# Masked key sums turned round: a tuned attention layer on eight Trainium2 cores

## The chip, the cores and the metric

The kernel runs on all 8 cores of one Trainium2 chip, each core on its own 2 of the 16 batches. The metric is the device time of the slowest core in microseconds. The profile shows one execution on the slowest core.

## The reference

Per batch: 512 rows of width 384, 12 heads of width 32, an additive matrix `adj` of 512x512, then the residual and a layer norm.

```python
q = (x @ Wq.T).reshape(B, N, NUM_HEADS, HEAD)
k = (x @ Wk.T).reshape(B, N, NUM_HEADS, HEAD)
v = (x @ Wv.T + bv).reshape(B, N, NUM_HEADS, HEAD)
a = einsum('bnhd,bmhd->bhnm', q, k) * SCALE + adj[:, None, :, :]
pad_mask = all(a == 0, axis=-1)
a = where(pad_mask[..., None], -inf, a)
a = nan_to_num(softmax(a, axis=-1))
o = einsum('bhnm,bmhd->bnhd', a, v).reshape(B, N, HIDDEN)
return layernorm(x + o @ Wo.T + bo)
```

A row whose scores are all zero must give zeros. The kernel finds such rows by two tests: the row's maximum is zero, and the sum of the row is zero. The sum of a row of scores is the query times the sum of all keys of that head, plus the sum of the `adj` row. The products of queries with the summed keys are what the change is about.

## The kernel before, in words

**Tiling.** A group is 4 heads (128 channels); there are 3 groups in a batch and 2 batches. A unit is one head and one tile of 128 queries against all 512 keys, so a group has 16 units and a core 96. They are numbered s = 0 to 95. For each unit TensorE computes the scores (`scores`, L657), VectorE adds `adj` and takes the maximum (`row_max`, L881), ScalarE takes the exponential (L789) with the sum read out behind it, TensorE transposes the result in four 128x128 matmuls into a turn bank (`turn_p`, L668), and VectorE (`VECTOR_UNITS`) or ScalarE (the others) copies it to `pt` (L1025, L837). There are two turn banks, so the transposes of a unit wait for the copy two units before. Scores run 3 units ahead, maxima and exponentials 2.

**Order.** Every engine has its own order of work, a loop over s with tables for what stands between. On TensorE a step is: scores of s+3, weighted sums that are due (`weigh_v`, L688, at `PV_AT`), the transposes of s, and the chunks that are due. A weighted sum takes 32 columns of V as weights for each of the 4 heads, each in a column group of the array of its own, with the 512 or 256 turned columns moving in float32; each such matmul runs as two passes. A key piece is 8 matmul records.

**Chunks.** `CHUNKS` lists the work that fills TensorE between units, as (steps, kind, index, batch, bank): projections of keys, queries, values and output in three thirds, each third at its own step; the transposes of the reciprocals ("r"); and the key sums ("lin"). They use two banks of PSUM. The first piece of a chunk waits until the chunk before in its bank has been read (`bank_free`); VectorE reads value and output chunks one step after the last third, the low parts of keys and queries likewise, and ScalarE their high parts in the same step.

**Key sums.** When ScalarE rounds a key chunk, it also sums it over the keys, and spreads the sum over four columns with a mask, one column for each head (`k_sum_heads`, L806). `linear_sums` (L592) then takes each of four 128x128 query tiles as weights and moves these 4 columns. VectorE copies the 128x16 result into `lin` (L914), and GpSimd's `spread` or, for the last half group, VectorE's `last_live` reads it. The sums of the first group stand at the start, those of the others in `CHUNKS` at 7, 21, 30, 42 and 68.

**Loading.** Keys and queries are restacked by DMAs on SyncE's queue once their chunk is split (`stack`); they gate the scores of the group. The second batch's input is split by GpSimd (`x_parts`, L439, L441).

Of the kernel before, what the change touches and what calls it, by code (L numbers as in the profile page):

```python
# [28 lines left out]
P = 128  # L29
# [24 lines left out]
KQ_SLOTS = 2  # L54
STACK_SLOTS = 2
PT_SLOTS = 3
SCORE_BANKS = 3
TURN_BANKS = 2

# [11 lines left out]
def columns(t):  # L71
# [12 lines left out]
    ((0,), 'v', 0, 0, 1),  # L84
    ((2, 2, 3), 'v', 1, 0, 0),
    ((4, 5, 6), 'v', 2, 0, 1),
    ((7,), 'lin', 1, 0, 0),
    ((8, 10, 11), 'v', 3, 0, 1),
    ((9, 11, 15), 'k', 2, 0, 0),
    ((13, 13, 16), 'q', 2, 0, 1),  # L90
    ((21,), 'lin', 2, 0, 0),
    ((20,), 'r', 0, 0, 1),
    ((23, 24, 26), 'k', 0, 1, 0),
    ((25, 27, 28), 'q', 0, 1, 1),
    ((31, 32, 36), 'k', 1, 1, 1),
    ((30,), 'lin', 0, 1, 0),
    ((33,), 'r', 1, 0, 0),
    ((37, 39, 40), 'q', 1, 1, 1),
    ((42,), 'lin', 1, 1, 0),
    ((42, 44, 47), 'k', 2, 1, 1),  # L100
    ((43, 45, 50), 'v', 0, 1, 0),
    ((52,), 'r', 2, 0, 0),
    ((51, 53, 54), 'v', 1, 1, 1),
    ((55, 56, 61), 'v', 3, 1, 0),
    ((57, 58, 60), 'v', 2, 1, 1),
    ((62, 62, 63), 'q', 2, 1, 1),
    ((68,), 'r', 0, 1, 1),
    ((68,), 'lin', 2, 1, 0),
    ((72, 72, 74), 'o', 0, 0, 0),
    ((74, 76, 77), 'o', 1, 0, 1),  # L110
    ((77, 79, 80), 'o', 2, 0, 0),
    ((83,), 'r', 1, 1, 1),
# [56 lines left out]
def done_chunks(step):  # L169

    return [chunk for chunk in CHUNKS if chunk[0][-1] == step]
# [10 lines left out]
def wait(engine, semaphore, count):  # L182

    if count > 0:
        engine.wait_ge(semaphore, count)


def build(nc, x_t, x, adj, w0, w1, w2, w3, w4, w5, w6, w7, bv, bo, out):
    weights = (w0, w1, w2, w3, w4, w5, w6, w7)
    with ExitStack() as ctx:  # L190
        def sb(name, shape, dt=F32):
            return ctx.enter_context(nc.sbuf_tensor(name, shape, dt))
# [5 lines left out]
            return ctx.enter_context(nc.semaphore(name))  # L198

        ident = sb("ident", [P, P])  # L200
        head_mask = sb("head_mask", [P, A])
        warm = sb("warm", [P, N], BF16)
        bv_rows, bo_rows = sb("bv_rows", [P, D]), sb("bo_rows", [P, D])
        w_hi, w_lo = sb("w_hi", [P, 4, G, D], F32R), sb("w_lo", [P, 4, G, D], F32R)
# [10 lines left out]
        ot_hi, ot_lo = sb("ot_hi", [P, G, N], F32R), sb("ot_lo", [P, G, N], F32R)  # L215
        neg_max, row_sum = sb("neg_max", [P, TOTAL]), sb("row_sum", [P, TOTAL])
        k_sum = sb("k_sum", [P, G])
        k_sum_heads = sb("k_sum_heads", [P, A], F32R)
        lin = sb("lin", [P, TOTAL])
        adj_sum = sb("adj_sum", [P, B, NT])  # L220
        max_zero, live = sb("max_zero", [P, UNITS_G]), sb("live", [P, UNITS_G])
        recip, recip_live = sb("recip", [P, UNITS_G]), sb("recip_live", [P, UNITS_G])
# [86 lines left out]

        def heads(ap):  # L310
            return ap.rearrange("p (h a n) -> p h a n", a=A, n=PER_HALF)

        def adj_sum_heads(i):

# [97 lines left out]
        def _(pool):  # L412
# [36 lines left out]
            def spread(i):  # L449


                b, g, halves = sums[i]
                own, of_all = sum_units(i)
                done = 6 * i
                pool.wait_ge(lin_read, G * b + g + 1)
                pool.wait_ge(adj_summed, HALVES * (b + 1))
                wait(pool, stats, done)
                nc.gpsimd.tensor_tensor(heads(live[:, own]), heads(lin[:, of_all]), adj_sum_heads(i), ALU.add).then_inc(stats, 1)
                pool.wait_ge(stats, done + 1)
                nc.gpsimd.tensor_scalar(live[:, own], live[:, own], 0.0, None, ALU.is_equal).then_inc(stats, 1)  # L460
                pool.wait_ge(max_done, of_all.stop)
                nc.gpsimd.tensor_scalar(max_zero[:, own], neg_max[:, of_all], 0.0, -1.0, ALU.is_equal, ALU.mult).then_inc(stats, 1)
                pool.wait_ge(stats, done + 3)
                nc.gpsimd.tensor_tensor(live[:, own], live[:, own], max_zero[:, own], ALU.mult).then_inc(stats, 1)
                pool.wait_ge(stats, done + 4)
                nc.gpsimd.tensor_scalar(live[:, own], live[:, own], 1.0, None, ALU.add).then_inc(stats, 1)
                pool.wait_ge(stats, done + 5)
                pool.wait_ge(recip_made, i + 1)
                nc.gpsimd.tensor_tensor(recip_live[:, own].rearrange("p (h n a) -> p h a n", a=A, n=PER_HALF), heads(recip[:, own]),
                                        heads(live[:, own]), ALU.mult).then_inc(stats, 1)  # L470

                wait(pool, r_done, i)
                pool.wait_ge(stats, done + 6)
                nc.gpsimd.tensor_copy(recip_heads[:, own, :], recip_live[:, own].unsqueeze(2).broadcast_to([P, own.stop - own.start, HD])).then_inc(recip_ready, 1)
# [48 lines left out]
        def _(pe):  # L523
# [62 lines left out]
            def linear_sums(b, g, bank):  # L586

                pe.wait_ge(k_sum_ready, G * b + g + 1)
                pe.wait_ge(kq_hi_ready, 2 * (G * b + g) + 2)
                for t in range(NT):  # L590
                    rows = slice(t * P, (t + 1) * P)
                    last = pe.matmul(bank[:, t * A:(t + 1) * A], qt_hi[:, (G * b + g) % KQ_SLOTS, rows], k_sum_heads[:, :], start=True, stop=True)  # L592
                last.then_inc(lin_done, 1)

            def first_v(bank):
# [141 lines left out]
            for s in range(TOTAL):  # L737
# [3 lines left out]
                    scores(s + SCORES_AHEAD)  # L741
                for i, m in pv_pieces(s):
                    weigh_v(i, m)
                if s < TURN_BANKS:

                    bank_free(FIRST_CHUNKS[first_bank.index(turn_bank[s])] + (0,))
# [5 lines left out]
                        chunk("o", t, B - 1, last_bank[t], range(G - 1))  # L752
                turn_p(s)
                for n, (steps, kind, index, b, own) in enumerate(CHUNKS):
                    if s in steps:
                        if s == steps[0]:
                            bank_free(before_in_bank(own, n))
                        if len(steps) > 1:
                            for piece, at in enumerate(steps):
                                if at == s:  # L760
                                    chunk(kind, index, b, chunk_bank[own], range(piece, piece + 1))
                        else:
                            chunk(kind, index, b, chunk_bank[own])
# [13 lines left out]
        def _(act):  # L777
# [14 lines left out]
            def chunk(kind, index, b, bank):  # L792
                n = G * b + index
                if kind == "k":
# [7 lines left out]
                        act.wait_ge(lin_done, n + 1 - KQ_SLOTS)  # L802
                    nc.scalar.activation(kt_hi[:, n % KQ_SLOTS, :], bank[:, :], ACT.Copy, accum_out=k_sum[:, index:index + 1]).then_inc(kq_hi_ready, 1)  # L803
                    act.wait_ge(kq_hi_ready, 2 * n + 1)
                    wait(act, lin_done, n)
                    nc.scalar.activation(k_sum_heads[:, :], head_mask[:, :], ACT.Copy, scale=k_sum[:, index:index + 1]).then_inc(k_sum_ready, 1)  # L806
                if kind == "q":
                    act.wait_ge(kq_done, 2 * n + 2)
                    nc.scalar.activation(qt_hi[:, n % KQ_SLOTS, :], bank[:, :], ACT.Copy, scale=SCALE).then_inc(kq_hi_ready, 1)
# [64 lines left out]
        def _(dve):  # L874
# [24 lines left out]
            def chunk(kind, index, b, bank):  # L899
# [9 lines left out]
                                                   ALU.mult, ALU.subtract).then_inc(kq_lo_ready, 1)  # L909
                if kind == "lin":  # L910
                    dve.wait_ge(lin_done, G * b + index + 1)
                    first = b * UNITS + index * UNITS_G
                    of_heads = bank[:, 0:UNITS_G].rearrange("p (h n a) -> p h a n", h=HALVES, n=PER_HALF)
                    nc.vector.tensor_copy(heads(lin[:, first:first + UNITS_G]), of_heads).then_inc(lin_read, 1)  # L914
                if kind == "v":
                    dve.wait_ge(bv_loaded, 16)
                    dve.wait_ge(v_done, NT * b + index + 1)
# [46 lines left out]
            def last_live():  # L964
# [3 lines left out]
                dve.wait_ge(adj_summed, HALVES * B)  # L968

                dve.wait_ge(recip_ready, LAST_SUM)  # L970
                nc.vector.tensor_tensor(heads(live[:, own]), heads(lin[:, of_all]), adj_sum_heads(LAST_SUM), ALU.add).then_inc(last_stats, 1)
                dve.wait_ge(max_done, TOTAL)
                nc.vector.tensor_scalar(max_zero[:, own], neg_max[:, of_all], 0.0, -1.0, ALU.is_equal, ALU.mult).then_inc(last_stats, 1)
                dve.wait_ge(last_stats, 2)
# [75 lines left out]
            for s in range(TOTAL):  # L1050
# [4 lines left out]
                if s in RECIP_AT:  # L1055
                    reciprocals(RECIP_AT.index(s))
                for steps, kind, index, b, own in done_chunks(s - VECTOR_READS_AFTER):
                    chunk(kind, index, b, chunk_bank[own])
                if s in DIVIDE_AT:
                    divide_o(DIVIDE_AT.index(s))  # L1060
                if s in VECTOR_UNITS:
# [54 lines left out]
```

## Time and profile before

| what | value |
| --- | --- |
| median of 3 runs | 163.16 us (162.41 to 164.1) |
| the profiled execution, its own time | 161.65 us |
| its span, slowest core | 159.8 us (all cores 159.1 to 159.8) |
| granted TensorE clock, cores | 0.989 to 0.999 |
| TensorE matmul busy | 151.8 us (95%) |
| VectorE busy | 128.4 us (80%) |
| ScalarE busy | 121.0 us (76%) |
| GpSimd busy | 51.6 us (32%) |

The span is from the first to the last instruction of the core; the time of the execution holds some 1.9 us more. Matmuls overlap, so a row's duration is longer than the step from its start to the next start; prices on TensorE are differences of starts.

### The profile page before, as it was taken

The page shows a single profiled execution, that of the slowest core. Times are in us where ns is not written, and L with a number is a line of the kernel's source. Part 1 is how long each engine was busy: PE and PEld are TensorE (multiplying, and loading weights), DVE is VectorE, ACT ScalarE, POOL GpSimd, SP SyncE. Part 2 cuts the span into 40 slices and gives each one's busy share as a digit, 9 for nine tenths or more (in the row PEclk, how much of TensorE's full clock was granted, in tenths as well). Part 3 has the DMA queues.
Part 4 walks back from the last instruction along what each step waited for, and adds up shares of the span by engine and source line. Part 5 has one row for each costly group of instructions (what it writes and reads, how often), then busy time and mean ns, then how long its engine had stood idle before and what let it go on. Part 6 is the DMA issues. An engine that isn't in the chain of part 4 may idle for free.

```text
span 159.8 us, 3480 instructions; the slowest of 8 cores (159.1 to 159.8 us)
## 1 busy us (share of the span) xinstructions
PE 151.8 (95%) x1031; PEld 113.3 (71%) x1031; DVE 128.4 (80%) x332; ACT 121.0 (76%) x293; POOL 51.6 (32%) x92
## 2 busy tenths in 40 slices
PE   7699999999999999999999999999999999999960
PEld 2287879888558888548885869966598846868750
DVE  0466969988989997558798749998799996998793
ACT  3348679898678999949989968986969967896200
POOL 2002405008895682000412004750004880372212
PEclk9999999999999999999999999999999999999997
DMA  4996999995699008296247900007810111001022
GB/s 140 196 296 211 183 252 260 250 206 152 189 201 201 4 0 184 49 242 166 92 139 180 202 10 0 4 2 164 197 32 4 51 49 53 0 2 49 4 98 98
DMA packets 10674, 19.23 MB, mean 120 GB/s; under 512 B 1696, under 2 KB 4768, under 8 KB 10656
## 3 DMA queue, kind: packets, MB, share of 16 engines
q1 hardware_dynamic: 10656, 19.01, 46.8%
q8 instruction: 9, 0.15, 0.4%
q14 instruction: 9, 0.07, 0.2%
HBM read 8.00 MB, written 1.57 MB: 60 GB/s over the span
## 4 chain that ended last, share of the span: by engine, by line
PE 90%; DMA 3%; ACT 2%; DVE 1%; issue 1%; SPq 1%; POOLq 0%; POOL 0%; ACTq 0%
PE turn_bank L668 29%; PE chunk_bank L537 24%; PE o_bank L688 14%; PE score_bank L657 13%; DMA pt<-w 3%; PE score_bank L537 3%; PE chunk_bank L630 2%; PE turn_bank L569 1%; PE score_bank L637 1%; PE chunk_bank L592 1%; PE chunk_bank L569 1%; PE chunk_bank L602 1%; ACT w_hi L781 1%; POOLq L190 0%; DVE kq_parts L908 0%
## 5 line engine op out<-in xcount | busy, mean ns | idle before, releaser
L789 ACT ACTIVATE p_rows<-p_rows,neg_max 128x512 f32<-128x512 f32 x96 | 68.7, 717 | 8.4 <-DVE neg_max L881 8.0
L881 DVE CUSTOM_DVE_ANT_0 p_rows<-score_bank,adj_rows 128x512 f32<-128x512 f32 x94 | 62.6, 682 | 3.1 <-PE score_bank L657 1.8
L668 PEld LDWEIGHTS turn_bank<-ident,p_rows 128*128 128x128 f32 x384 | 45.4, 141 | 20.0 <-ACT p_rows L789 10.2
L668 PE MATMUL turn_bank<-ident,p_rows 128*128 128x128 f32 x384 | 58.8, 276 | 0.0
L837 ACT ACTIVATE pt<-turn_bank 128x512 f32<-128x512 f32 x52 | 30.7, 591 | 10.4 <-PE turn_bank L668 9.4
L657 PE MATMUL score_bank<-kq_stack 96*128 96x512 f32 x88 | 38.3, 435 | 0.0
L1025 DVE COPY pt<-turn_bank 128x512 f32<-128x512 f32 x44 | 30.2, 686 | 6.9 <-PE turn_bank L668 6.5
L688 PE MATMUL o_bank<-pt,v_rows 128*32 128x512 f32 (+1 forms) x224 | 23.5, 537 | 0.0
L789 ACT ACTIVATION_READ_ACCUMULATOR p_rows<-p_rows,neg_max 128x1 f32 x96 | 18.2, 190 | 0.0
L657 PEld LDWEIGHTS score_bank<-kq_stack 96*128 96x128 f32 x88 | 16.6, 189 | 0.9
L480 POOL TENSOR_TENSOR ot_lo<-o_cols,ot_hi 128x512 fp32r<-128x512 f32 x3 | 3.9, 1295 | 31.6 <-ACT ot_hi L828 31.6
L537 PE MATMUL chunk_bank<-xt_hi,w_hi 128*128 128x512 f32 x30 | 13.7, 455 | 0.0
L688 PEld LDWEIGHTS o_bank<-pt,v_rows 128*32 128x32 f32 x224 | 5.8, 109 | 9.7 <-issue 8.8
L537 PE MATMUL chunk_bank<-xt_hi,w_lo 128*128 128x512 f32 x30 | 11.8, 394 | 0.0
L537 PE MATMUL chunk_bank<-xt_lo,w_hi 128*128 128x512 f32 x30 | 11.7, 392 | 0.0
L480 POOL TENSOR_TENSOR xt_lo<-o_cols,xt_hi 128x512 fp32r<-128x512 f32 (+1 forms) x3 | 3.3, 1103 | 24.5 <-ACT xt_hi L828 24.5
L430 POOL TENSOR_TENSOR w_lo<-pt,w_hi 128x384 fp32r<-128x384 f32 (+1 forms) x3 | 4.7, 1571 | 20.0 <-ACT w_hi L781 20.0
L537 PE MATMUL chunk_bank<-w_hi,xt_hi 128*128 128x384 f32 x24 | 9.9, 413 | 0.0
L537 PE MATMUL chunk_bank<-w_lo,xt_hi 128*128 128x384 f32 x24 | 8.1, 338 | 0.0
L537 PE MATMUL chunk_bank<-w_hi,xt_lo 128*128 128x384 f32 x24 | 8.1, 337 | 0.0
L903 DVE TENSOR_TENSOR kq_parts<-chunk_bank,kq_parts 128x512 fp32r<-128x512 f32 x6 | 4.1, 690 | 4.8 <-ACT kq_parts L803 4.7
L881 DVE DVE_READ_ACCUMULATOR2_ANT neg_max<- 128x1 f32 x96 | 8.0, 83 | 0.0
(113 smaller groups left out, 211.6 us busy)
## 6 DMA issues: line engine op xcount, KB each, us to landing
kq_stack<-kq_parts SPq DMA_DIRECT2D x72, 128.0 KB, 2.5
adj_rows<-adj SPq DMA_DIRECT2D x8, 256.0 KB, 4.7
x_cols<-x_t SPq DMA_DIRECT2D x6, 256.0 KB, 4.4
resid<-x SPq DMA_DIRECT2D x2, 768.0 KB, 5.8
out<-resid SPq DMA_DIRECT2D x8, 192.0 KB, 1.9
pt<-w SPq DMA_DIRECT2D x6, 192.0 KB, 6.9
pt<-w SPq DMA_DIRECT2D x1, 576.0 KB, 9.1
resid<-w SPq DMA_DIRECT2D x1, 576.0 KB, 5.6
```

Of the source, the lines that this page charges most:

```text
L430: nc.gpsimd.tensor_tensor(w_lo[:, w, :, cols], w_raw(i), w_hi[:, w, :, cols].bitcast(F32), ALU.subtract).then_inc(w_lo_by_pool, 1)
L480: nc.gpsimd.tensor_tensor(lo[:, g, cols], o_cols[:, cols], hi[:, g, cols].bitcast(F32), ALU.subtract).then_inc(o_lo_ready, 1)
L537: last = pe.matmul(dst, left[i][:, t, left_cols], right[j][:, t, right_cols], start=(t == 0 and i == j), stop=(t == G - 1 and i == 1))
L569: return pe.matmul(bank[:, :], weight(w)[part][:, t, 0:P], x_part[:, t, :], start=(t == 0 and part == 0 and x_part is xt_hi), stop=(t == G ...
L657: pe.matmul(bank_of(u)[:, :], q_stack[:, slot, a, rows], k_stack[:, slot, a, :], start=True, stop=True).then_inc(scores_done, 1)
L668: last = pe.transpose(turn_bank[u % TURN_BANKS][:, m * P:(m + 1) * P], p_rows[:, u % SLOTS, m * P:(m + 1) * P], ident[:, :])
L688: last = pe.matmul(o_bank[a * HD:(a + 1) * HD, sum_cols(i)], v_rows[:, m, head:head + HD], keys, start=(m == 0), stop=(m == NT - 1), tile_ ...
L789: nc.scalar.activation(p_rows[:, u % SLOTS, :], p_rows[:, u % SLOTS, :], ACT.Exp, bias=neg_max[:, column(u):column(u) + 1], scale=-1.0, ac ...
L837: nc.scalar.activation(pt[:, h % PT_SLOTS, a, :, n2 * P:(n2 + 1) * P], turn_bank[u % TURN_BANKS][:, :].rearrange("p (m n) -> p m n", m=NT) ...
L881: nc.vector.tensor_tensor_reduce(p_rows[:, u % SLOTS, :], bank_of(u)[:, :], adj_rows[:, t, :], -1.0, BIG, ALU.add, ALU.min, neg_max[:, col ...
L903: nc.vector.tensor_tensor(kt_lo[:, slot, :], bank[:, :], kt_hi[:, slot, :].bitcast(F32), ALU.subtract).then_inc(kq_lo_ready, 1)
L1025: nc.vector.tensor_copy(pt[:, h % PT_SLOTS, a, :, n2 * P:(n2 + 1) * P], turn_bank[u % TURN_BANKS][:, :].rearrange("p (m n) -> p m n", m=NT ...
```

## The change

The sums' operands change places. The summed keys, spread by the mask over 32 columns (4 in use, 28 zero), become float32 weights of a 128x32 column group; four such matmuls, one for each column group j, move the queries 32j to 32j+31 of every tile, 128 columns each. The result is 128x128 with the sums of 32 queries as rows, and VectorE turns it by 32x32 blocks into `lin`, which now has two slots; `k_sum_heads` has two slots as well. The sums stand directly behind weighted sums of the same step, ahead of the transposes, at 18, 20, 36, 54 and 67; VectorE reads them in the same step instead of the next. The first thirds of five projection chunks stand one to four units sooner (9 to 7, 23 to 21, 31 to 30, 43 to 41, 72 to 68).

```diff
-    ((7,), 'lin', 1, 0, 0),
     ((8, 10, 11), 'v', 3, 0, 1),
-    ((9, 11, 15), 'k', 2, 0, 0),
+    ((7, 11, 15), 'k', 2, 0, 0),
     ((13, 13, 16), 'q', 2, 0, 1),
-    ((21,), 'lin', 2, 0, 0),
+    ((18,), 'lin', 1, 0, 0),
+    ((20,), 'lin', 2, 0, 0),
     ((20,), 'r', 0, 0, 1),
-    ((23, 24, 26), 'k', 0, 1, 0),
+    ((21, 24, 26), 'k', 0, 1, 0),
     ((25, 27, 28), 'q', 0, 1, 1),
-    ((31, 32, 36), 'k', 1, 1, 1),
-    ((30,), 'lin', 0, 1, 0),
+    ((30, 32, 36), 'k', 1, 1, 1),
     ((33,), 'r', 1, 0, 0),
+    ((36,), 'lin', 0, 1, 0),
     ((37, 39, 40), 'q', 1, 1, 1),
-    ((42,), 'lin', 1, 1, 0),
     ((42, 44, 47), 'k', 2, 1, 1),
-    ((43, 45, 50), 'v', 0, 1, 0),
+    ((41, 45, 50), 'v', 0, 1, 0),
     ((52,), 'r', 2, 0, 0),
     ((51, 53, 54), 'v', 1, 1, 1),
+    ((54,), 'lin', 1, 1, 0),
...
+    ((67,), 'lin', 2, 1, 0),
     ((68,), 'r', 0, 1, 1),
-    ((68,), 'lin', 2, 1, 0),
-    ((72, 72, 74), 'o', 0, 0, 0),
+    ((68, 72, 74), 'o', 0, 0, 0),
...
-        head_mask = sb("head_mask", [P, A])
+        head_mask = sb("head_mask", [P, HD])
-        k_sum_heads = sb("k_sum_heads", [P, A], F32R)
-        lin = sb("lin", [P, TOTAL])
+        k_sum_heads = sb("k_sum_heads", [P, KQ_SLOTS, HD])
+        lin = sb("lin", [P, LIN_SLOTS, NT, HD])
...
-                for t in range(NT):
-                    rows = slice(t * P, (t + 1) * P)
-                    last = pe.matmul(bank[:, t * A:(t + 1) * A], qt_hi[:, (G * b + g) % KQ_SLOTS, rows], k_sum_heads[:, :], start=True, stop=True)
+                queries = qt_hi[:, (G * b + g) % KQ_SLOTS, :].bitcast(F32).rearrange("p (t j r) -> p j t r", t=NT, j=A)
+                for j in range(A):
+                    own = slice(HD * j, HD * j + HD)
+                    last = pe.matmul(bank[own, 0:P].rearrange("p (t r) -> p t r", t=NT), k_sum_heads[:, (G * b + g) % KQ_SLOTS], queries[:, j],
+                                     start=True, stop=True, tile_position=(0, HD * j))
                 last.then_inc(lin_done, 1)
...
                 for i, m in pv_pieces(s):
                     weigh_v(i, m)
+                for n, (steps, kind, index, b, own) in enumerate(CHUNKS):
+                    if kind == "lin" and s in steps:
+                        bank_free(before_in_bank(own, n))
+                        chunk(kind, index, b, chunk_bank[own])
...
                 for n, (steps, kind, index, b, own) in enumerate(CHUNKS):
-                    if s in steps:
+                    if kind != "lin" and s in steps:
...
-                    wait(act, lin_done, n)
-                    nc.scalar.activation(k_sum_heads[:, :], head_mask[:, :], ACT.Copy, scale=k_sum[:, index:index + 1]).then_inc(k_sum_ready, 1)
+                    wait(act, lin_done, n + 1 - KQ_SLOTS)
+                    nc.scalar.activation(k_sum_heads[:, n % KQ_SLOTS], head_mask[:, :], ACT.Copy, scale=k_sum[:, index:index + 1]).then_inc(k_sum_ready, 1)
...
-                    first = b * UNITS + index * UNITS_G
-                    of_heads = bank[:, 0:UNITS_G].rearrange("p (h n a) -> p h a n", h=HALVES, n=PER_HALF)
-                    nc.vector.tensor_copy(heads(lin[:, first:first + UNITS_G]), of_heads).then_inc(lin_read, 1)
+                    n = G * b + index
+                    wait(dve, recip_ready, n + 1 - LIN_SLOTS)
+                    nc.vector.transpose(lin[:, n % LIN_SLOTS].rearrange("p t c -> p (t c)"), bank[:, 0:P]).then_inc(lin_read, 1)
...
                 for steps, kind, index, b, own in done_chunks(s - VECTOR_READS_AFTER):
-                    chunk(kind, index, b, chunk_bank[own])
+                    if kind != "lin":
+                        chunk(kind, index, b, chunk_bank[own])
+                for steps, kind, index, b, own in done_chunks(s):
+                    if kind == "lin":
+                        chunk(kind, index, b, chunk_bank[own])
```

## Rows read from the trace of the kernel before

**Rows 1.** Cores: span and mean granted TensorE clock, the slowest.
```profile
core 2: 159.8 us, clock 0.994
```

**Rows 2.** The page: busy time and share (1), chain by engine (4).
```profile
PE 151.8 (95%) x1031; PEld 113.3 (71%) x1031; DVE 128.4 (80%) x332; ACT 121.0 (76%) x293; POOL 51.6 (32%) x92
...
PE 90%; DMA 3%; ACT 2%; DVE 1%; issue 1%; SPq 1%; POOLq 0%; POOL 0%; ACTq 0%
```

**Rows 3.** Timeline of TensorE, transposes of units 21 to 25: start, duration, engine, line.
```profile
47.57 0.60 PE L668 MATMUL turn_bank<-ident,p_rows 128*128 128x128 f32 x4
47.93 0.59 PE L592 MATMUL chunk_bank<-k_sum_heads,kq_parts 128*128 128x4 f32 x4
...
48.69 0.60 PE L668 MATMUL turn_bank<-ident,p_rows 128*128 128x128 f32 x4
...
49.37 0.60 PE L668 MATMUL turn_bank<-ident,p_rows 128*128 128x128 f32 x4
...
50.79 0.60 PE L668 MATMUL turn_bank<-ident,p_rows 128*128 128x128 f32 x4
...
52.15 0.60 PE L668 MATMUL turn_bank<-ident,p_rows 128*128 128x128 f32 x4
```

**Rows 4.** Timeline of all engines, 49 to 51 us: ScalarE's rows.
```profile
49.33 0.60 ACT L837 ACTIVATE pt<-turn_bank 128x512 f32<-128x512 f32 x1
...
49.83 0.71 ACT L789 ACTIVATE p_rows<-p_rows,neg_max 128x512 f32<-128x512 f32 x1
...
50.43 0.19 ACT L789 ACTIVATION_READ_ACCUMULATOR p_rows<-p_rows,neg_max 128x1 f32 x1
```

**Rows 5.** Timeline of all engines, 13 to 15 us.
```profile
13.46 0.69 DVE L908 SCALAR_TENSOR_TENSOR kq_parts<-turn_bank,kq_parts 128x512 fp32r<-128x512 f32 x1 [0.54 <-ACT kq_parts L809]
...
14.21 0.19 PEld L637 LDWEIGHTS score_bank<-kq_parts 32*128 32x128 f32 x3
```

**Rows 6.** Timeline of TensorE: weighted sums and the transposes behind them.
```profile
41.20 1.92 PE L688 MATMUL o_bank<-pt,v_rows 128*32 128x512 f32 x16
43.06 0.66 PE L668 MATMUL turn_bank<-ident,p_rows 128*128 128x128 f32 x4
...
140.03 1.07 PE L688 MATMUL o_bank<-pt,v_rows 128*32 128x256 f32 x16
141.03 0.66 PE L668 MATMUL turn_bank<-ident,p_rows 128*128 128x128 f32 x4
```

**Rows 7.** Groups by line and form: busy us, mean ns | idle before, releaser.
```profile
L668 PEld LDWEIGHTS turn_bank<-ident,p_rows 128*128 128x128 f32 x384 | 45.4, 141 | 20.0 <-ACT p_rows L789 10.2 <-issue 3.3
...
L1025 DVE COPY pt<-turn_bank 128x512 f32<-128x512 f32 x44 | 30.2, 686 | 6.9 <-PE turn_bank L668 6.5
...
L688 PEld LDWEIGHTS o_bank<-pt,v_rows 128*32 128x32 f32 x224 | 5.8, 109 | 9.7 <-issue 8.8
...
L914 DVE COPY lin<-chunk_bank 128x16 f32<-128x16 f32 x5 | 0.8, 159 | 0.0
```

**Rows 8.** Timeline of GpSimd, 42 to 50 us.
```profile
43.22 1.28 POOL L441 TENSOR_TENSOR xt_lo<-x_cols,xt_hi 128x512 fp32r<-128x512 f32 x1
```

**Rows 9.** Timeline of all engines, 27 to 30 us: unit 8.
```profile
28.28 0.55 DVE L918 TENSOR_TENSOR v_rows<-chunk_bank,bv_rows 128x384 f32<-128x384 f32 x1
28.30 0.60 PE L668 MATMUL turn_bank<-ident,p_rows 128*128 128x128 f32 x4
...
28.89 0.44 PE L537 MATMUL chunk_bank<-w_hi,xt_hi 128*128 128x384 f32 x1
```

**Rows 10.** Timeline of all engines, 58 to 60 us: unit 30.
```profile
58.29 0.69 DVE L908 SCALAR_TENSOR_TENSOR kq_parts<-chunk_bank,kq_parts 128x512 fp32r<-128x512 f32 x1
...
58.31 0.60 PE L668 MATMUL turn_bank<-ident,p_rows 128*128 128x128 f32 x4
```

**Rows 11.** Timeline of all engines, 117 to 120 us: unit 74.
```profile
117.99 0.72 ACT L789 ACTIVATE p_rows<-p_rows,neg_max 128x512 f32<-128x512 f32 x1 [0.17 <-DVE neg_max L881]
...
118.98 0.60 PE L668 MATMUL turn_bank<-ident,p_rows 128*128 128x128 f32 x4
```

More of the change, by code:

```diff
@@ L56 @@
 PT_SLOTS = 3
+LIN_SLOTS = 2
 SCORE_BANKS = 3
@@ L311, in heads, with lin_heads @@
             return ap.rearrange("p (h a n) -> p h a n", a=A, n=PER_HALF)
+        def lin_heads(i):
+            b, g, halves = sums[i]
+            tiles = lin[:, (G * b + g) % LIN_SLOTS, halves[0] * PER_HALF:(halves[-1] + 1) * PER_HALF, 0:A]
+            return tiles.rearrange("p (h n) a -> p h a n", n=PER_HALF)
         def adj_sum_heads(i):
@@ L457, in spread @@
                 wait(pool, stats, done)
-                nc.gpsimd.tensor_tensor(heads(live[:, own]), heads(lin[:, of_all]), adj_sum_heads(i), ALU.add).then_inc(stats, 1)
+                nc.gpsimd.tensor_tensor(heads(live[:, own]), lin_heads(i), adj_sum_heads(i), ALU.add).then_inc(stats, 1)
                 pool.wait_ge(stats, done + 1)
@@ L970, in last_live @@
                 dve.wait_ge(recip_ready, LAST_SUM)
-                nc.vector.tensor_tensor(heads(live[:, own]), heads(lin[:, of_all]), adj_sum_heads(LAST_SUM), ALU.add).then_inc(last_stats, 1)
+                nc.vector.tensor_tensor(heads(live[:, own]), lin_heads(LAST_SUM), adj_sum_heads(LAST_SUM), ALU.add).then_inc(last_stats, 1)
                 dve.wait_ge(max_done, TOTAL)
```

## The prediction

> **What bounds the kernel now.** First the spans of the cores: the slowest, core 2, takes 159.8 us at a granted TensorE clock of 0.994 [rows 1], so clock is no issue. Then the page: TensorE is busy for 151.8 of them, and 90% of the chain that ended last is TensorE's [rows 2]. So a microsecond taken out of TensorE's order of work can be worth a microsecond, until another engine is late. The timeline of TensorE shows how the unit is built. A bare unit, score matmul and four transposes, is 49.37 - 48.69 = 0.68 us [rows 3]. Unit 24, with one third of a key projection, is 52.15 - 50.79 = 1.36, so a third is 0.68; unit 23, with one too, is 1.42 [rows 3]. Two bare units in a row are too short for ScalarE: after transposes that start at 48.69 and run 0.60 [rows 3] it copies them out from 49.33, starts the next exponential at 49.83 and has its sum read at 50.43 + 0.19 = 50.62 [rows 4]. Where ScalarE takes the turned tile, the transposes two units later therefore come no sooner than 50.62 - 48.69 + 0.05 (the last number for the handover) = 1.98 us later, and two bare units would be 1.36. This price of a lean pair, 0.62, is what decides the case.
>
> The profiled execution was 161.65 us, 1.9 outside the span, and the three runs had a median of 163.16; I work in differences and add them to 163.16.
>
> **The sums themselves, taken out.** Unit 21 with the masked key sums lasts 48.69 - 47.57 = 1.12, the bare one after it 0.68 [rows 3]: four loads of 128 columns with 4 columns moving cost 0.44. Five such places leave: -2.20 us of TensorE. The sixth, at the start, is hidden: the score burst behind it starts at 14.21, and VectorE's low part of the query chunk for which it waits starts at 13.46 and runs 0.69, to 14.15 [rows 5]. The new form there (at most 0.4, below) begins at about 13.6 and also ends by about 14.1; I cost it at nothing, and up to 0.2 if that cover fails.
>
> **The sums put in.** Four matmuls, one for each column group, with 128 float32 columns moving, directly behind weighted sums of the same tiling in units 18, 20, 36, 54 and 67. No row shows 128 columns of that kind. Two keys' pieces of 512 columns take 43.06 - 41.20 = 1.86, two of 256 columns 141.03 - 140.03 = 1.00 [rows 6]. The difference, 0.86 for two times 256 columns, is 0.43 for 256, so 128 columns are 0.22, and what remains of either, 0.14, is the cost of going into that tiling and out. Here it is already paid. From below: nothing excludes a little less than 0.22 if the loads vanish, but not less than zero work: 0.2. From above: the two passes each pay their load of 0.109 [rows 7] in full, 2 x (0.11 + 0.11) = 0.44. I take 0.22, because the 256-column rows, the nearest, show the loads fully hidden (0.43 is the streaming alone). Five times: +1.1, range +1.0 to +2.2. TensorE's work so falls by 1.1 us.
>
> At this point a rule speaks against the change. In rows 6 the loads cost nothing although all the tiles use the same 128 rows. The Trainium skill (TensorE: Matmul & The Clock Gate, Part 3, The mechanism) says that a weight load overlaps matmuls in flight only when its row group differs; by that, each pass would pay for its load, 5 x 0.44 = 2.2 would come in, and TensorE would gain nothing; the trace disagrees at 256 and 512 columns.
>
> **VectorE and ScalarE.** The read of the sums is 0.159 for 16 columns and 0.686 for 512 in a plain copy [rows 7]; a 32x32-blockwise transpose of 128 columns is not in the trace. In proportion 0.28; ends 0.16 and 0.69; I take 0.28, so 0.12 more in each of six places. It now also stands one unit sooner, ahead of the copy of the unit's own turned tile, and waits for the sums. Behind that wait are that copy (which would have waited for the transposes just after the sums anyway) and the maximum of unit s+3. In units 18, 20 and 67 VectorE takes the tile itself, in 36 and 54 the next maximum waits under one or two pieces of weighted sums, when exponentials are far ahead. I cost it at nothing; with 0.69 instead, up to 0.5 each in units 18 and 20. The mask row of 32 columns instead of 4 on ScalarE is a few hundredths of a microsecond, six times, and its wait becomes a looser one. VectorE's read gets a new wait, for GpSimd's spread of the group two before, because `lin` has two slots: GpSimd has done it before the unit in every case (by the same order as before, its spreads follow units 16, 31, 48 and 63, the reads stand at 20, 36, 54 and 67), so nothing queues behind it. GpSimd reads the sums much later in every group, so their delay (up to 12 units) hides. No DMA is moved: all chunks end in their old units, so the stacks leave when they did.
>
> **The thirds that move: zero work, but other gaps.** The third at 21 needs the first block of the second batch's low input part, which GpSimd has at 43.22 + 1.28 = 44.50 [rows 8], three microseconds ahead; the other four have their inputs and weights from earlier units. I walk through by place, with the shift of TensorE against before.
> - Units 7 to 13. Unit 7 has a third (0.68) instead of the sums (0.44), +0.24. Unit 8's own third had waited for VectorE's read of the chunk before in its bank, which ends at 28.28 + 0.55 = 28.83; its start is 28.89 though the transposes started at 28.30 and 0.36 later it could have begun [rows 9]. So the +0.24 vanishes. Unit 9 is lean now, -0.68. By the lean-pair price part of this returns in units 10 to 13; I take -0.36, about half, at unit 14.
> - Units 18 and 20: +0.22 each, shift +0.08.
> - Units 21 to 24. Unit 21: 0.68 for 0.44, +0.24, shift +0.32. Unit 23 loses its third, but units 22 and 23 are then a lean pair: 1.98 instead of the 2.10 (0.68 + 1.42) that they had. Only -0.12 is got for a third of 0.68. Shift +0.2.
> - Units 30 to 35. Unit 30's third (0.68 for 0.44) follows a bank that VectorE frees at 58.29 + 0.69 = 58.98, while the transposes start at 58.31 and the third could at 58.67 [rows 10]: a new wait of 0.3. Unit 31 is lean then, but the exponentials hold it; net over the stretch -0.4. Shift -0.2.
> - Unit 36: +0.22, shift 0.
> - Units 41 to 44: third from 43 to 41, the sums' 0.44 gone from 42. 42 is taken by ScalarE, 43 is lean; unit 44 comes when its exponential does. Net 0.
> - Units 54 and 67: +0.22 each, shift +0.45.
> - Units 68 to 74. Unit 68 has an output third (384 columns instead of 512, so 3/4 of 0.68, 0.51) for the sums, +0.1. Unit 72 loses one, -0.51. Unit 74's exponential starts at 117.99 and ends 0.80 later, 0.19 before the transposes at 118.98 [rows 11]; it hangs on VectorE's work after unit 71, shifted by +0.55, so TensorE gets back 0.1 to 0.2 only. Shift +0.35.
> Nothing after that can win it back: no edit touches the last 20 units.
>
> So the sum: -2.2 + 1.1 for the work, +1.45 for the new waits (0.3 for the bank at 30, the rest exponentials), +0.35 us. **Forecast: 163.16 + 0.35 = 163.5.**
>
> **Rivals.**
> *The work counts and the waits do not.* The exponentials are late only because TensorE was, and the shift of -1.1 stands: 162.1. For it: TensorE's 90% of the chain [rows 2]. Against it: the 1.98 of rows 4, which no change of TensorE's order shortens. If half of the waits come, 162.8, which lies in the range.
> *Slower: loads that don't hide.* Mechanism: behind a 128-column pass the next group's load (0.109) is as long as the pass (0.107), so it isn't covered as behind 256 columns. Place: the five units with sums. Price: up to 0.22 each, +1.1, on the forecast +0.35: 164.6. It decides from a load time above the pass time; these two are level, so it may begin. The rule of the Trainium skill above (TensorE: Matmul & The Clock Gate, Part 3) would make it certain. Against it: in rows 6 load and matmul of 256 columns show no sum at all, and the next loads start with the pass.
> *The change doesn't do what it says.* If the four column groups run one after another instead of at once, each sum is 0.86, 5 x 0.64 more than forecast: 166.7. Rows 6 speak against it, since the weighted sums with the same groups do run together (16 matmuls of 512 in 1.86).
>
> **How the numbers follow.** Forecast 0.5, first rival 0.27, slower rival 0.15, one after another 0.03; 0.05 for what I don't see. What a measurement here can tell from no change is 1%, 1.6 us. From the runs shown, the median of three wanders by some 0.7. Range: from 162.1 less 0.4, to 164.6 plus 0.2: 161.7 to 164.8. Faster by over 1% needs the whole first rival and more: 0.08. Slower by over 1% needs the slower rival with luck against it, or the groups one after another: 0.1. Within 1%: 0.82.
>
> **What would show it.** The matmuls of the sums start right behind the weighted sums and lengthen them by 0.2 to 0.25 (0.44: slower rival; 0.86: third). TensorE's busy time falls by about 1. The idle time of the transposes' loads put down to the exponential grows by a microsecond from its 10.2 [rows 7]; if it doesn't, the first rival holds. The distance from the transposes of 22 to those of 24 is 1.98; the third at 30 starts 0.3 after the transposes' end; 74 is held by its exponential. VectorE's read is 0.28. I would be wrong if the read of the sums is far longer, or if leaner units let ScalarE and VectorE draw ahead over several units, which a pair-by-pair walk doesn't see.

## The result and the profile after

| | before | after |
| --- | --- | --- |
| median of 12 runs | 162.24 us | 162.79 us |
| ratio, 95% interval | | 1.0053 (1.0028 to 1.0079) |
| transposes of unit 7 to those of unit 95, median of the cores | 120.17 us | 120.77 us |
| the same, lowest and highest core | 120.14, 120.20 | 120.73, 120.81 |

The changed kernel is slower by half a per cent, 0.45 to 1.3 us: within the 1% that the prediction calls no change, and to the side that it forecast (+0.35). The forecast time itself, 163.5, is 0.7 above the measured one: its base, the median of three runs (163.16), stands 0.9 above the median of all twelve, so only the differences are compared below. The last two rows are the measure for that. They are worked out for each core from the starts of its 96 groups of transposes. Up to unit 7 a core's time depends on when its weights and inputs arrive; the transposes of unit 0 start 16.5 to 17.3 us after the first instruction before, 16.5 to 19.3 after. From unit 7 to 95 all cores agree within 0.08 us, so one profile shows a difference of 0.1 here.

The page of the changed kernel, its slowest core (core 1, the one that starts late): busy time, chain, and the groups of the transposes (matmuls, then their weight loads; the last columns are idle time before them and what ended it).

```profile
PE 152.4 (94%) x1055; PEld 113.3 (70%) x1055; DVE 129.2 (80%) x332; ACT 120.8 (74%) x293; POOL 51.6 (32%) x92
...
PE 82%; ACT 5%; DMA 4%; issue 3%; DVE 3%; SPq 0%; POOLq 0%; POOL 0%; ACTq 0%; DVEq 0%
...
L677 PE MATMUL turn_bank<-ident,p_rows 128*128 128x128 f32 x384 | 58.8, 276 | 1.0 <-ACT p_rows L802 1.0
L677 PEld LDWEIGHTS turn_bank<-ident,p_rows 128*128 128x128 f32 x384 | 45.3, 141 | 18.2 <-ACT p_rows L802 8.6
```

This core had 2.5 us more of waiting at the start, so its chain isn't to be compared with [rows 2]. Core 0 starts nearly alike in both. From unit 7 to unit 95 on that core (timeline of TensorE, before and then after):

```profile
26.99 0.60 PE L668 MATMUL turn_bank<-ident,p_rows 128*128 128x128 f32 x4
...
147.17 0.60 PE L668 MATMUL turn_bank<-ident,p_rows 128*128 128x128 f32 x4
```
```profile
26.78 0.60 PE L677 MATMUL turn_bank<-ident,p_rows 128*128 128x128 f32 x4
...
147.54 0.60 PE L677 MATMUL turn_bank<-ident,p_rows 128*128 128x128 f32 x4
```

120.18 before, 120.76 after. Busy times of the same two stretches (length, then busy time of TensorE, its loads, VectorE, ScalarE and GpSimd, clock, DMA):

```profile
26.99:147.17 120.18, 120.14 (x837) 90.12 (x836) 103.39 (x269) 103.14 (x253) 43.50 (x73) 1.00 0.43 108
```
```profile
26.78:147.54 120.76, 119.62 (x858) 89.27 (x857) 104.07 (x269) 102.71 (x253) 43.38 (x73) 1.00 0.39 102
```

TensorE's busy time fell by 0.5 only, its idle time rose from 0.04 to 1.14, and so it is on every core. (Over the whole span the cores lie between 151.8 and 152.4 us busy before and between 151.0 and 152.4 after, since the start is in it.) But busy time isn't work here. The row of four transposes is 0.60 long while the next instruction starts 0.36 after it [rows 3], so the first 0.24 of a wait behind transposes counts as busy. Counted in steps from start to start, five sums of 0.44 went and five of 0.22 came: 1.1 us less work. As the stretch is 0.6 longer, 1.7 us of new waiting must stand in it, of which 1.1 show as idle time. The page shows 1.0 of that in one place: the idle time of the transposes' matmuls, which was 0.0, is now 1.0, ended by ScalarE's exponential. The same wait in the row of their loads fell from 10.2 [rows 7] to 8.6. That row also counts a load as idle while the matmuls before it still stream, so it was the wrong row to look at.

Where it goes, as shift of each unit's transposes against before, all set to 0 at unit 7 (medians of 8 cores). e1, e5, e6 and e7 are edits of the changed kernel, told in the next section: the five thirds back in their old units; one third at 22; one rounding at 45; both of the last two.

| at unit | forecast | after | e1 | e5 | e6 | e7 |
| --- | --- | --- | --- | --- | --- | --- |
| 8 | +0.24 | +0.25 | -0.17 | +0.25 | +0.25 | +0.25 |
| 14 | -0.36 | -0.45 | -0.01 | -0.46 | -0.46 | -0.46 |
| 21 | +0.08 | -0.02 | +0.42 | -0.02 | -0.02 | -0.02 |
| 23 | +0.3 | +0.24 | +0.35 | +0.24 | +0.24 | +0.24 |
| 25 | +0.2 | +0.20 | +0.38 | -0.23 | +0.19 | -0.23 |
| 31 | | +0.65 | +0.36 | +0.33 | +0.64 | +0.33 |
| 35 | -0.2 | -0.02 | +0.37 | -0.34 | -0.03 | -0.34 |
| 44 | 0 | +0.23 | +0.61 | -0.09 | -0.23 | -0.54 |
| 68 | +0.45 | +0.74 | +1.10 | +0.41 | +0.22 | -0.09 |
| 73 | +0.05 | +0.29 | +1.09 | -0.04 | -0.23 | -0.54 |
| 74 | +0.35 | +0.68 | +1.09 | +0.35 | +0.17 | -0.15 |
| 95 | +0.35 | +0.60 | +1.12 | +0.28 | +0.08 | -0.23 |

Four places of the changed kernel in its rows (core 0). The sums behind the weighted sums of unit 18, TensorE:

```profile
40.33 1.92 PE L697 MATMUL o_bank<-pt,v_rows 128*32 128x512 f32 x16
42.07 0.40 PE L600 MATMUL chunk_bank<-kq_parts,k_sum_heads 128*32 128x128 f32 x8
42.41 0.66 PE L677 MATMUL turn_bank<-ident,p_rows 128*128 128x128 f32 x4
42.82 0.49 PE L666 MATMUL score_bank<-kq_stack 96*128 96x512 f32 x1
43.14 0.60 PE L677 MATMUL turn_bank<-ident,p_rows 128*128 128x128 f32 x4
```

From the weighted sums to the transposes it is 42.41 - 40.33 = 2.08 instead of 1.86 [rows 6], so 0.22 for the sums, paid in each of the five places (the steps that hold them grew by 0.22, 0.21, 0.24, 0.22 and 0.21). The read is VectorE's blockwise transpose; loads of the sums below it (mean ns):

```profile
L928 DVE STREAM_TRANSPOSE lin<-chunk_bank 128x128 f32<-128x128 f32 x5 | 1.6, 315 | 3.7 <-PE chunk_bank L600 3.7
...
L600 PEld LDWEIGHTS chunk_bank<-kq_parts,k_sum_heads 128*32 128x32 f32 x40 | 1.3, 110 | 3.0 <-issue 3.0
```

The lean pair 22 and 23 (all engines; the three groups of transposes are units 22, 23 and 24):

```profile
48.52 0.60 PE L677 MATMUL turn_bank<-ident,p_rows 128*128 128x128 f32 x4
...
49.15 0.60 ACT L850 ACTIVATE pt<-turn_bank 128x512 f32<-128x512 f32 x1 [0.34 <-PE turn_bank L677]
49.19 0.60 PE L677 MATMUL turn_bank<-ident,p_rows 128*128 128x128 f32 x4
...
49.65 0.71 ACT L802 ACTIVATE p_rows<-p_rows,neg_max 128x512 f32<-128x512 f32 x1
...
50.26 0.19 ACT L802 ACTIVATION_READ_ACCUMULATOR p_rows<-p_rows,neg_max 128x1 f32 x1
...
50.51 0.66 PE L677 MATMUL turn_bank<-ident,p_rows 128*128 128x128 f32 x4 [0.48 <-ACT p_rows L802]
```

ScalarE copies the tile of 22 out at 49.15, starts the exponential of 24 at 49.65 and has it read at 50.45; TensorE stands idle for 0.48, and 24 comes 50.51 - 48.52 = 1.99 after 22. The transposes behind this wait are 0.66 long instead of 0.60, and unit 24 lasts 1.42 instead of 1.36. The third at unit 30, which waits for VectorE's read of its bank:

```profile
58.08 0.69 DVE L921 SCALAR_TENSOR_TENSOR kq_parts<-chunk_bank,kq_parts 128x512 fp32r<-128x512 f32 x1
58.09 0.60 PE L677 MATMUL turn_bank<-ident,p_rows 128*128 128x128 f32 x4
...
58.83 0.50 PE L544 MATMUL chunk_bank<-xt_hi,w_hi 128*128 128x512 f32 x1
```

It starts at 58.83, 0.74 after the transposes instead of 0.36.

The sixth sums, hidden at the start (VectorE's low part of the query chunk, the sums, the first scores behind them):

```profile
13.03 0.69 DVE L921 SCALAR_TENSOR_TENSOR kq_parts<-turn_bank,kq_parts 128x512 fp32r<-128x512 f32 x1 [0.56 <-ACT kq_parts L822]
...
13.15 0.42 PE L600 MATMUL turn_bank<-kq_parts,k_sum_heads 128*32 128x128 f32 x8
13.78 0.50 PE L646 MATMUL score_bank<-kq_parts 32*128 32x512 f32 x3 [0.20 <-DVE kq_parts L921]
```

The scores still wait for VectorE, 13.78 - 13.03 = 0.75 behind the start of its part; before, it was 14.21 - 13.46 = 0.75 to their loads [rows 5]. So the new form costs nothing there.

### The profile page after: what moved, and what is told of

The parts are those of the page before. It is cut to its first block, busy times and chain, and to the rows that moved or that the text cites. A ratio compares the mean times of both kernels' runs of the same rounds, so it can differ in the third digit from the quotient of the medians.

```text
span 162.4 us, 3531 instructions; the slowest of 8 cores (159.6 to 162.4 us)
## 1 busy us (share of the span) xinstructions
PE 152.4 (94%) x1055; PEld 113.3 (70%) x1055; DVE 129.2 (80%) x332; ACT 120.8 (74%) x293; POOL 51.6 (32%) x92
## 4 chain that ended last, share of the span: by engine, by line
PE 82%; ACT 5%; DMA 4%; issue 3%; DVE 3%; SPq 0%; POOLq 0%; POOL 0%; ACTq 0%; DVEq 0%
PE turn_bank L677 26%; PE chunk_bank L544 21%; PE o_bank L697 14%; PE score_bank L666 11%; DMA pt<-w 4%; PE score_bank L544 3%; ACT p_rows L802 2%; PE turn_bank L576 2%; PE chunk_bank L639 2%; PE chunk_bank L576 1%; PE score_bank L646 1%; ACT pt L850 1%; DVE kq_parts L921 1%; DVE p_rows L894 1%; PE chunk_bank L600 1%
```

## The experiments

Each is an edit of the changed kernel; e1, e5, e6 and e7 are the columns of the table above. Times of 7 to 95 are medians of 8 cores.

**Sums only (e1).** The five first thirds back in their old units.

```diff
-    ((7, 11, 15), 'k', 2, 0, 0),
+    ((9, 11, 15), 'k', 2, 0, 0),
...
-    ((68, 72, 74), 'o', 0, 0, 0),
+    ((72, 72, 74), 'o', 0, 0, 0),
```

> The changed kernel with the five first thirds back in their old units (9, 23, 31, 43, 72); only the sums' new form and places remain. Measured by the stretch from the transposes of unit 7 to those of unit 95, which is 120.17 us before and 120.78 in the changed kernel on every core. My theory (the 0.44 us of old sums were taken out where an exponential or a bank is what TensorE waits for next, the 0.22 of the new ones go in where TensorE is behind): of the removed work only that of unit 42 or 68 comes through, so this is 121.0, 0.2 to 0.3 slower than the changed kernel and 0.8 slower than before. Rival (the time lost comes from the moved thirds, whose lean pairs cost more than they fill; the work counts): 120.17 - 1.1 = 119.1.

Measured: 121.28, +1.12 against before; ratio 1.0054 (1.0017 to 1.0091). The rival, 119.1, falls by two microseconds. It is 0.5 slower than the changed kernel, not 0.2 to 0.3: none of the five removed 0.44 arrives. The table's column shows it: -0.17 at unit 8 is 0 at 14, the +0.42 of the sums at 18 and 20 is +0.38 at 25 in spite of the sums gone from 21, and so at each place. What is left is five times 0.22. So the sums alone would be a loss, and the moved thirds together mend half of it. Not each of them helps: from unit 21 to 25 this kernel gains 0.04 and the changed kernel loses 0.22, so the move of the third from 23 to 21 costs 0.26.

**The old form in the new places (e2).**

```diff
-                for j in range(A):
-                    own = slice(HD * j, HD * j + HD)
-                    last = pe.matmul(bank[own, 0:P].rearrange("p (t r) -> p t r", t=NT), k_sum_heads[:, (G * b + g) % KQ_SLOTS], queries[:, j],
-                                     start=True, stop=True, tile_position=(0, HD * j))
+                for t in range(NT):
+                    rows = slice(t * P, (t + 1) * P)
+                    last = pe.matmul(bank[:, t * A:(t + 1) * A], qt_hi[:, (G * b + g) % KQ_SLOTS, rows], k_sum_heads[:, (G * b + g) % KQ_SLOTS], start=True, stop=True)
...
-                    nc.vector.transpose(lin[:, n % LIN_SLOTS].rearrange("p t c -> p (t c)"), bank[:, 0:P]).then_inc(lin_read, 1)
+                    nc.vector.tensor_copy(lin[:, n % LIN_SLOTS].rearrange("p t c -> p (t c)"), bank[:, 0:UNITS_G]).then_inc(lin_read, 1)
```

> The changed kernel with the sums in their old form (query tiles of 128 columns as weights, 4 columns moving, a plain 128x16 copy by VectorE), but in the new places behind the weighted sums, and with the moved thirds. My theory: in these places TensorE is behind, so all of the price difference arrives: 0.44 instead of 0.21 in each of five places, +1.1 to +1.2 against the changed kernel, 121.9 us from unit 7 to unit 95. Rival (the places hide the sums under waits as the old ones did): within 0.3 of 120.8.

Measured: 121.86, +1.09 against the changed kernel; ratio to before 1.0108 (1.0038 to 1.0178). At unit 18, TensorE:

```profile
40.54 1.92 PE L695 MATMUL o_bank<-pt,v_rows 128*32 128x512 f32 x16
42.40 0.61 PE L599 MATMUL chunk_bank<-k_sum_heads,kq_parts 128*128 128x4 f32 x4
42.86 0.65 PE L675 MATMUL turn_bank<-ident,p_rows 128*128 128x128 f32 x4
```

42.86 - 40.54 = 2.32, 0.46 for the sums. The +0.24 in each of five places makes 1.2, nearly all of which arrives: in these places TensorE is what is late.

**The sums behind the transposes (e3).**

```diff
-                for n, (steps, kind, index, b, own) in enumerate(CHUNKS):
-                    if kind == "lin" and s in steps:
-                        bank_free(before_in_bank(own, n))
-                        chunk(kind, index, b, chunk_bank[own])
...
                 turn_p(s)
+                for n, (steps, kind, index, b, own) in enumerate(CHUNKS):
+                    if kind == "lin" and s in steps:
+                        bank_free(before_in_bank(own, n))
+                        chunk(kind, index, b, chunk_bank[own])
```

> The changed kernel with the new sums in the same units, but behind the unit's transposes instead of directly behind the weighted sums, so that TensorE goes into the 32-column tiling and out of it once more for each. My theory: 0.14 us for that (0.86 of the 1.00 us of two 256-column pieces is streaming) comes on top of 0.21, five times: +0.7 against the changed kernel, 121.5 us from unit 7 to unit 95, a little less if a lean unit behind absorbs it. Rival (going in and out is hidden behind the transposes' or the scores' own drain): 120.8.

Measured: 122.36, +1.6 against the changed kernel, twice the +0.7 that was expected. Unit 18, TensorE:

```profile
42.25 0.66 PE L677 MATMUL turn_bank<-ident,p_rows 128*128 128x128 f32 x4
42.84 0.43 PE L600 MATMUL chunk_bank<-kq_parts,k_sum_heads 128*32 128x128 f32 x8
43.20 0.51 PE L666 MATMUL score_bank<-kq_stack 96*128 96x512 f32 x1
43.54 0.60 PE L677 MATMUL turn_bank<-ident,p_rows 128*128 128x128 f32 x4
```

From the transposes of 18 to those of 19 it is 43.54 - 42.25 = 1.29; with no sums between them it is 0.73 (43.14 - 42.41 in the changed kernel, above). So the sums cost 0.56 there, 0.22 of streaming and 0.34 for going into the 32-column tiling and out. The rows show both ends of it. The sums start 42.84 - 42.25 = 0.59 behind the transposes; without them the scores start there 42.82 - 42.41 = 0.41 behind, so 0.18 go to the way in. The scores start 43.20 - 42.84 = 0.36 behind the sums instead of 0.22 and the transposes 0.34 behind the scores instead of 0.32, so 0.16 go to the way out. My 0.14 was the part that two lengths of weighted sums have in common between their own first start and the next; it left out what lies ahead of that start. The Trainium skill (TensorEngine Tiling (Array Packing), Key Properties) says that changing the tiling mode drains TensorE; this run agrees, at 0.34 us: the sums' start moves from 0.41 to 0.59 behind the transposes, close to the end of their row of 0.66. Alone, the new form is dearer than the old (0.56 against 0.44). It pays only beside the weighted sums.

**The read twice (e4).** VectorE's transpose of the sums is done once more, into a spare tile.

```diff
+                    wait(dve, lin_read, n)
+                    nc.vector.transpose(spare[:, :], bank[:, 0:P])
                     nc.vector.transpose(lin[:, n % LIN_SLOTS].rearrange("p t c -> p (t c)"), bank[:, 0:P]).then_inc(lin_read, 1)
```

> The changed kernel with VectorE's blockwise transpose of the sums done twice, the first time into a spare tile. Measured 0.31 us for one. My theory (VectorE's read isn't what TensorE waits for): within 0.15 of 120.78 us from unit 7 to unit 95. Rival (the loss comes from VectorE, whose read is longer than the copy and stands ahead of the copy out of the turn bank): the second read costs as much as the first, 0.2 to 0.3 in each of the places 18, 20 and 67, where VectorE takes the tile: 121.4 or more.

Measured: 120.80, +0.03. A second read of 0.31 us in the new place costs nothing, so VectorE's longer read isn't the cause.

**A third at 22 (e5), the rounding at 45 (e6), both (e7).**

```diff
-    ((21, 24, 26), 'k', 0, 1, 0),
+    ((22, 24, 26), 'k', 0, 1, 0),
...
-ROUND_AT = [24, 41, 56, 74, 86, 93]
+ROUND_AT = [24, 45, 56, 74, 86, 93]
```

> The changed kernel with the first third of the second batch's first key chunk in unit 22 instead of 21, so that units 21 and 22 are no longer followed by the lean pair 22 and 23 in which ScalarE takes the tile of 22. My theory: unit 22 then stands 0.68 behind 21, 23 stands 1.36 behind 22, and 24 comes when its exponential does, which starts sooner: 0.3 to 0.4 us less from unit 7 to unit 95 (120.4). Rival (it is VectorE's maxima of 23 and 24 that set these units): no more than 0.1 less.

> The changed kernel with ScalarE's rounding of the second group's output moved from unit 41 to unit 45, where ScalarE is idle. My theory: it stands on ScalarE ahead of the copy of unit 42's tile and so ahead of the exponential of 44, for which TensorE waits once the sums have left unit 42; moving it gives back the 0.44 us that were lost there: 120.35 us from unit 7 to unit 95. Rival (unit 44 waits for the round trip of the tile of 42, not for ScalarE's queue): 120.8, unchanged.

> Both of these edits in one kernel. My theory: the gains stand in different stretches and add up to 0.7 to 0.8 us, 120.0 to 120.1 us from unit 7 to unit 95, level with the kernel before (120.17) or up to 0.2 faster. Rival (what is gained at 22 is only lent, and lost at the next exponential): 120.4 or more.

Measured: 120.45, 120.25 and 119.94. Gains of 0.33 and 0.53 alone, 0.83 together. With the third at 22 the shift at 25 falls by 0.43, and 0.1 of it returns at 31 to 35. (These are medians; one core of e5 took 121.76, because its step from unit 12 to 13 was 1.37 longer, with the scores there idle for 1.13 until a DMA of stacked keys had landed.) For the rounding, first the changed kernel around units 42 to 44 (all engines; L841 is the rounding), then with the rounding at 45:

```profile
76.06 0.60 PE L677 MATMUL turn_bank<-ident,p_rows 128*128 128x128 f32 x4
...
76.69 0.62 ACT L841 ACTIVATE ot_hi<-o_cols 128x512 fp32r<-128x512 f32 x1
...
77.22 0.58 ACT L850 ACTIVATE pt<-turn_bank 128x512 f32<-128x512 f32 x1
...
77.43 0.60 PE L677 MATMUL turn_bank<-ident,p_rows 128*128 128x128 f32 x4
77.69 0.71 ACT L802 ACTIVATE p_rows<-p_rows,neg_max 128x512 f32<-128x512 f32 x1
...
78.31 0.19 ACT L802 ACTIVATION_READ_ACCUMULATOR p_rows<-p_rows,neg_max 128x1 f32 x1
...
78.55 0.66 PE L677 MATMUL turn_bank<-ident,p_rows 128*128 128x128 f32 x4 [0.28 <-ACT p_rows L802]
```
```profile
76.57 0.60 PE L677 MATMUL turn_bank<-ident,p_rows 128*128 128x128 f32 x4
...
77.21 0.60 ACT L850 ACTIVATE pt<-turn_bank 128x512 f32<-128x512 f32 x1
...
77.70 0.71 ACT L802 ACTIVATE p_rows<-p_rows,neg_max 128x512 f32<-128x512 f32 x1
...
77.94 0.60 PE L677 MATMUL turn_bank<-ident,p_rows 128*128 128x128 f32 x4
...
78.32 0.19 ACT L802 ACTIVATION_READ_ACCUMULATOR p_rows<-p_rows,neg_max 128x1 f32 x1
...
78.62 0.60 PE L677 MATMUL turn_bank<-ident,p_rows 128*128 128x128 f32 x4
```

The unit 42 transposes start at 76.06 and 76.57. In the first, ScalarE's rounding keeps the copy of 42's tile until 77.22, and TensorE is idle for 0.28 until the exponential of 44 is done (44 stands 1.12 behind 43); in the second the copy starts as soon as the tile is there, 0.64 after the transposes' start, and 44 stands 0.68 behind 43, a bare unit without a wait. (43 is 1.37 behind 42 in both.) The whole kernel with both edits: median 161.66 us against 161.95 of before in the same call, ratio 0.9984 (0.9956 to 1.0011): level with before by its runs, and 0.23 us shorter from unit 7 to 95. It was not run beside the changed kernel; their ratios to before, 0.9984 and 1.0053, have intervals that don't meet.

**VectorE takes the tile of 22 (e8).**

```diff
-..., 20, 21, 23, 25, ...
+..., 20, 21, 22, 23, 25, ...
```

> The changed kernel with VectorE instead of ScalarE taking the turned tile of unit 22. My theory (the lean pair 22 and 23 costs what it does because ScalarE has to copy the tile before it can start the exponential of 24): the transposes of 24 stand less than 1.98 us behind those of 22, about 1.8, and 0.1 to 0.2 us of it reaches unit 95 unless VectorE, which now has one copy more, holds the units up to 28. Rival (the exponential of 24 waits for its maximum): the distance stays at 1.99 or grows.

Measured: the pair 22 to 24 falls to 1.56, but 7 to 95 rises to 120.96, +0.2. Units 22 and 24, and between them ScalarE's exponential of 24:

```profile
48.81 0.60 PE L677 MATMUL turn_bank<-ident,p_rows 128*128 128x128 f32 x4
...
49.50 0.72 ACT L802 ACTIVATE p_rows<-p_rows,neg_max 128x512 f32<-128x512 f32 x1 [0.39 <-DVE neg_max L894]
...
50.13 0.19 ACT L802 ACTIVATION_READ_ACCUMULATOR p_rows<-p_rows,neg_max 128x1 f32 x1
...
50.37 0.65 PE L677 MATMUL turn_bank<-ident,p_rows 128*128 128x128 f32 x4
```

The exponential starts at 49.50, 0.69 after the transposes of 22 instead of 1.13: the copy had held it, and now its maximum does. So ScalarE's copy makes the lean pair long, more than I had thought (1.56, not 1.8). All of it and more is lost between 26 and 31, where the shift against the changed kernel goes from -0.43 to +0.2; the edit adds nothing but VectorE's copy, so that is what it costs there.

**Single thirds back (e9, e10, e11).** The third at 30 back to 31, the one at 68 to 72, the one at 7 to 9, one at a time; the first as a diff:

```diff
-    ((30, 32, 36), 'k', 1, 1, 1),
+    ((31, 32, 36), 'k', 1, 1, 1),
```

> The changed kernel with only the first third of the second batch's second key chunk back from unit 30 to 31. Theory one (as the prediction had it): at 30 this third waits for its bank, but with unit 31 lean the stretch 30 to 35 still gains 0.4 us; undone, +0.4 from unit 7 to unit 95, 121.2. Theory two (from the stretch as measured, which gained only 0.2: the wait for the bank eats half): +0.2, 121.0. Rival (the bank's wait makes the move worthless): 120.8 or less.

> The changed kernel with only the first third of the output chunk back from unit 68 to 72. My theory: with the sums gone and no third in 68, unit 70 waits for its exponential; with the third there, unit 74 does, so both orders lose the 0.44 of the sums: within 0.1 of 120.78 us from unit 7 to unit 95. Rival (the move of this third is part of what makes the changed kernel slow, since it shortens only a stretch in which 74 waits): 120.4.

> The changed kernel with only the first third of the third key chunk back from unit 7 to 9. My theory: unit 7's removed sums then only lengthen the wait of unit 8's third for its bank (VectorE's read of the value chunk), and unit 9 is as long as before, so the stretch 7 to 14 is 9.75 us again instead of 9.31: 121.2 from unit 7 to unit 95. Rival (the 0.44 come from the sums' leaving, wherever the third stands): 120.8.

Measured: 120.95, 120.90, 121.24. At 30 the move is worth 0.17, the size of theory two. With the third back, unit 30 lasts 1.31 and unit 31 1.42; with it moved, 1.78 and 0.67. So of the 0.75 gained in the lean unit 31, 0.47 are lost in unit 30, where the third waits for its bank, and 0.1 more by unit 35. At 68 it is worth 0.13, slightly more than my bound of 0.1, and not harmful. At 7 it is worth 0.46, the one removed sum that comes through: unit 8's wait for its bank swallows the longer unit 7, and unit 9 is bare with its exponential ready.

## Why the prediction was right, and which terms were off

The forecast was +0.35 by a sum of -1.1 for work and +1.45 for new waits. Measured between units 7 and 95: +0.60, of -1.1 and +1.7. The mechanism and the sign held: the work went, and waits for exponentials and a bank took back more than it. The sizes held in most places, and where they didn't, some of the misses cancel.

- *Price of the sums.* 0.44 out and 0.22 in were right (0.46 and 0.22 in the same place). By the rule of the Trainium skill (TensorE: Matmul & The Clock Gate, Part 3, The mechanism) that a load overlaps only under another row group, it had to be 0.44; the trace disagrees also where load and pass are equally long (0.110, and half of the 0.22 for two passes). The slower rival that hung on it is out, and so is the third, of groups one after another.
- *Put in.* All of it arrives, as booked: +0.21 to +0.24 at 18, 20, 36, 54 and 67. Experiment e2 shows the same for a bigger price.
- *Taken out.* That the removed work is given back is shown by the first experiment: none arrives without the thirds. The rival that the waits don't count (1.1 us faster) is out by it, and by the result.
- *The lean pair.* 1.98 forecast, 1.99 measured. That the shift at 25 is +0.20, forecast and measured, is luck: from 21 to 25 it is +0.22 and not +0.12, mostly since unit 24 lasts 0.06 longer behind its wait, and that makes up for the 0.09 missed in units 7 to 13. That ScalarE's copy is behind it is shown by e8, and that the place of the third decides by e5.
- *The mis-sized step: units 30 to 35.* "Net over the stretch -0.4", measured -0.21. The prediction's own terms don't add up to -0.4: +0.24 for the third instead of the sums, +0.3 for its bank and -0.68 for the lean unit 31 make -0.14. The -0.4 is what comes without the 0.3 (-0.44), which was named, listed in the closing sum, and never counted; "but the exponentials hold it" could only have made the gain smaller. What the steps show: unit 30 grew from 1.32 to 1.78, +0.46. The wait for the bank is 0.38 (58.83 instead of 58.45), but in the old unit 30 some 0.2 of waiting were already there, beyond its 1.12 for a bare unit and the sums. The lean unit 31 fell from 1.42 to 0.67 and gave its third back in full, so no exponential held it; 0.08 went by unit 35. This step is 0.2 of the 0.25 by which the sum was off. With the 0.3 counted the sum would have been about +0.6, as measured, with the other misses cancelling by luck.
- *Units 7 to 13*: -0.36, a guess at half, was -0.45. *Units 68 to 74*: -0.1 against -0.06, held by the exponential of 74 as forecast (+0.29 at 73, +0.68 at 74). "Nothing after that can win it back" missed a little: 0.08 are won back by unit 95. A further 0.07 came in between units 54 and 67, outside the sums.
- *Read of the sums*: 0.28 taken, 0.315 measured; costed at nothing, and nothing it is, by e4. The hidden sums at the start cost nothing either (0.75 in both, above).
- *The bound of 0.14 for the tiling* was wrong by more than half (0.34), without effect on the sum, since no sums stand alone.
- *The signs named for work and waits* both misled. TensorE's busy time was to fall by about 1 and fell by 0.5 in this stretch; the idle time of the loads was to grow by a microsecond and fell, while that of the matmuls rose from 0.0 to 1.0. By its own words ("if it doesn't, the first rival holds") the prediction would have given the case to the rival that the result excludes.

## What to carry to other kernels

Work taken from the bound engine is worth what the next waiter leaves: before removing it, look at how long ago the operand of the next instruction was ready, and remove it where that is long. Short steps need the round trip of the other engines (here transposes, copy, exponential: 1.98 us for two units) and two in a row fall below it; put the filler between them, and move the other engines' side work out of that round trip. Price a change on a pipelined engine by the steps between starts: its busy time hides the first part of every wait. A small matmul in another tiling belongs directly beside others of that tiling.

## What the runs showed of the hardware

Going into the 32-column tiling and out for four small matmuls between transposes and scores costs 0.34 us. Four column groups with 128 float32 columns stream in 0.22, with loads of 0.110 wholly hidden; the 40 loads of the five places occupy 1.3 us together, so those of different column groups run side by side. VectorE's 32x32 transpose of 128x128 float32 out of PSUM takes 0.315, against 0.69 for a copy of 128x512. And before and after the change the eight cores of an execution agree within 0.08 us over 120 us, while their starts differ by up to 2.8; in e5, e7 and e9 one core each still lost 1.4 or 0.2 at unit 12.
